# A graph layer with attention mix and experts: the mix of a block spread over two blocks, the experts taken in pairs

**Profiler page.** One profiled execution on the slowest core, in us unless ns is written; L12 is line 12 of the kernel. 1 busy time (PEld: TensorE's weight loads), 2 busy tenths in 40 slices (PEclk: granted clock), 3 DMA queues, 4 the chain that ended last, 5 costly groups with the idle time before them and its releaser, 6 DMA issues.

```text
span 4293.0 us, 89964 instructions
## 1 busy us (share of the span) xinstructions
PE 3800.8 (89%) x27204; PEld 3081.5 (72%) x27205; DVE 2535.8 (59%) x8946; ACT 1196.0 (28%) x3161; POOL 3077.1 (72%) x3315
## 2 busy tenths in 40 slices
PE   5968888888887888878878999999999999999999
PEld 4856565565665655655657888888888888888888
DVE  8855555555555555555555666666666666666664
ACT  2521111001111110111013444444444444444444
POOL 3347777777777777777776777777777777777773
PEclk9988999989999989999998999999999999999999
DMA  4154444444444444444443444444444443444442
GB/s 155 47 192 129 134 125 133 132 125 132 132 127 133 129 127 133 126 132 133 126 131 101 118 119 116 119 119 116 118 119 116 118 119 115 119 118 115 120 118 63
DMA packets 269256, 525.71 MB, mean 122 GB/s; under 512 B 62088, under 2 KB 168080, under 8 KB 269200
## 3 DMA queue, kind: packets, MB, share of 16 engines
q0 software_dynamic: 150144, 410.19, 33.8%
q1 hardware_dynamic: 119056, 114.93, 8.1%
HBM read 471.66 MB, written 53.22 MB: 122 GB/s over the span
## 4 chain that ended last, share of the span: by engine, by line
PE 56%; DMA 15%; POOL 8%; DVE 7%; issue 7%; ACT 4%; SPq 1%; DVEq 1%; ACTq 0%; POOLq 0%
PE bank L1320 55%; DMA gs<-h_d,src_row 15%; POOL gs L571 8%; ACT L732 1%; ACT bank L732 1%; PE bank L1342 1%; DVE ss L1098 1%; DVE w L1222 1%; ACT w L735 1%; DVE rstd L752 1%; DVE rstd L751 1%; DVE rstd L753 1%; DVE st L760 1%; DVEq L1098 0%; DVE u L1258 0%
## 5 line engine op out<-in xcount | busy, mean ns | idle before, releaser
L571 POOL DMA_INDIRECT gs<-h_d,src_row x3126 | 2995.1, 958 | 995.5 <-issue 551.6
L1320 PE MATMUL bank<-gs,ss 128*128 128x256 f32 x7028 | 1922.7, 406 | 297.1 <-DMA gs<-h_d,src_row 290.2
L1320 PEld LDWEIGHTS bank<-gs,ss 128*128 128x128 f32 x7028 | 1283.9, 197 | 723.1 <-DMA gs<-h_d,src_row 536.1
L1098 DVE TENSOR_SCALAR ss<-iw,dst_all,ew_all 128x128 f32<-128x128 f32 x3514 | 986.5, 356 | 654.3 <-PE bank L1320 626.7
L732 ACT ACTIVATE bank<-bank,eb1c 128x128 f32<-128x128 f32 x1616 | 450.3, 341 | 630.7 <-PE bank L1320 619.4
L1320 PE MATMUL bank<-experts,w 128*128 128x256 f16 x4848 | 587.9, 273 | 27.4 <-DVE w L1222 27.3
L1320 PE MATMUL bank<-w,experts 128*128 128x128 f16 x9696 | 607.7, 219 | 0.0
L1320 PEld LDWEIGHTS bank<-w,experts 128*128 128x128 f16 x9696 | 571.9, 98 | 40.1 <-issue 16.6
L1222 DVE SCALAR_TENSOR_TENSOR w<-bank,w 128x512 f16<-128x512 f32 x404 | 277.8, 688 | 472.5 <-ACT w L735 469.1
L1320 PEld LDWEIGHTS bank<-experts,w 128*128 128x128 f16 x4848 | 459.1, 98 | 91.2 <-issue 29.0
L1216 DVE SCALAR_TENSOR_TENSOR u<-bank,mask_c,u 128x256 f32<-128x256 f32 x404 | 192.5, 476 | 90.2 <-PE bank L1320 88.1
(11 more groups left out here) (272 smaller groups left out, 3000.0 us busy)
## 6 DMA issues: line engine op xcount, KB each, us to landing
gs<-h_d,src_row POOLq DMA_INDIRECT x3126, 2.8
hself<-self_d SPq DMA_DIRECT2D x100, 128.0 KB
ew_in<-in_eW SPq DMA_DIRECT2D x49, 168.0 KB, 3.0
out<-u SPq DMA_DIRECT2D x51, 128.0 KB, 1.7
u<-xn_d SPq DMA_DIRECT2D x50, 128.0 KB, 3.5
h_d<-u SPq DMA_DIRECT2D x50, 128.0 KB, 2.1
self_d<-u SPq DMA_DIRECT2D x50, 128.0 KB, 2.8
u<-x_d SPq DMA_DIRECT2D x50, 128.0 KB
```

The source lines that it names most:

```text
L571: pool.indirect_dma_start(gs[:, n, :], None, table[:, :], bass.IndirectOffsetOnAxis(ap=src_row[:, c:c + 1], axis=0), element_offset=P * D) ...
L1098: m = dve.tensor_scalar(ss[:, u % S_SLOTS, :], iw[:, :], dst_all[:, c], ew_all[:, c], ALU.is_equal, ALU.mult)
L1320: return pe.matmul(out_ap, lhsT, rhs, start=first, stop=last, **kw)
```

**Starting point.**

- median of 3 executions: 4295.57 us (4293.42 to 4296.72)
- the profiled execution, own time: 4294.74 us
- its span: 4293.0 us
- TensorE busy: 3800.8 us (89%)
- VectorE busy: 2535.8 us (59%)
- ScalarE busy: 1196.0 us (28%)
- GpSimd busy: 3077.1 us (72%)
- DMA, mean over the span: 122 GB/s
- chain that ended last: TensorE 56%, DMA 15%, GpSimd 8%, VectorE 7%, issue 7%

**Reference program.**

```python
xn = layernorm(x)
# two graph convolutions on xn (this is _block, twice), then a projection
h   = layernorm(x) @ W.T
msg = h[src] * norm[:, None]                 # one gathered row per edge
x   = x + relu(segment_sum(msg, dst) + b)
gnn = x @ Wp.T + bp
# the mix: linear attention on xn, then two products
Q, K = elu(xn @ Wq) + 1, elu(xn @ Wk) + 1
msg = layernorm(attention(Q, K, xn @ Wv) @ Wm)
mix = xn + layernorm(relu(concat(xn, msg) @ W1) @ W2)
x   = x + gnn + mix
# the experts: top 2 of 8, all eight computed and masked
z   = layernorm(x)
mask = one_hot(top_k(z @ Wg + bg, 2)).sum(-2)
out = x + sum_e mask[:, e] * (gelu(z @ W1[e] + b1[e]) @ W2[e] + b2[e])
```

**Patch.** Layer 1: TensorE takes the messages of a block in four steps of eight (the last with twelve), not in eight of four. Up to its product with `wm` the mix of block w still runs in window w; its normalisation, the half of the hidden product that needs it, the ReLU, the product with `w2` and the last normalisation run in window w + 1. The half of the hidden product that needs only `xT` comes at the end of window w. The first window is without work of a block before it, and what is left of the last block stands behind the loop.

Layer 2: experts are taken two per step, an output product two experts behind its hidden product; window w holds experts 2 to 7 of block w - 2 and 0 and 1 of block w - 1. The first two windows run without experts; before, the kernel ran a blank block there and stored two blocks of rows that nobody reads. The sum over the experts begins from `u4`, and the product with the experts' biases is added after the fourth expert.

```diff
         def expert_of(w, k):
-            return (w, k + LATE) if k < NE - LATE else (w + 1, k - (NE - LATE))
+            return (w - 2, k + EARLY) if k < NE - EARLY else (w - 1, k - (NE - EARLY))
 ...
 # TensorE, layer 1: the new order
+            def window1(w, first=False, last=False):
+                uses = LAST_USES if last else USES
                 pe.wait_ge(s["acc_read"], w)
                 pe.wait_ge(s["self_in"], 16 * (w + 1))
                 mm(acc, ident[:, :], hself[:, :], True, True).then_inc(s["self_used"], 1)
-                for k in range(PIECES):
+                for d in range(PARTS_L1):
+                    messages(0, w, 2 * d, uses)
+                    messages(0, w, 2 * d + 1, uses)
+                    if d == PARTS_L1 - 1 and not last:
+                        messages(0, w, GROUPS - 1, uses)
+                    if d == 0:
 ...
+                        next_h_turn(w)
+                        if not first:
+                            norm_turn(w - 1)
+                    if d == 1:
+                        next_h(w)
+                        if not first:
+                            norm_rows(w - 1)
 ...
+                    if d == 2:
 ...
                         flip(5, u8, s["msg_tp"])
+                        if not first:
+                            rest_rows(w - 1)
+                    if d == 3:
 ...
                         by_rows(4, mT, wm, s["m_ps"])
 ...
+                        hidden_part(w, True)
 ...
             window1(W - 1, last=True)
+            next_h_turn(W)
+            next_h(W)
+            norm_turn(W - 1)
+            norm_rows(W - 1)
+            rest_rows(W - 1)
-            pe.sem_inc(s["y_ps"], 2 + LATE)
-            pe.sem_inc(s["hid_ps"], LATE)
             pe.wait_ge(s["ew_low"], W)
             pe.wait_ge(s["h2_done"], W + 1)
             over(1)
 # VectorE, the end of layer 1
             window1(W - 1, last=True)
+            tc = Chain(dve, s["dve_links"], ch.n + L1_FIRST, L1_LINKS, W - 1)
+            acc_rows(W - 1)
+            x1_rows(W - 1)
+            layer_norm(dve, tc, (u5[:, :], u3[:, :]))[0].then_inc(s["z1_done"], 1)
+            for k in range(1, 4):
+                scatter_group(W * USES, k, 0)
+            dve.wait_ge(s["m_ps"], W)
+            dve.wait_ge(s["mn_tp"], W - 1)
+            layer_norm(dve, tc, (wide(4), u7[:, :]))[0].then_inc(s["mn_done"], 1)
+            rest_rows(tc, W - 1)
 ...
-            dve.memset(u3[:, :], 0.0).then_inc(s["x2_done"], 1)
-            dve.memset(u8[:, :], 0.0).then_inc(s["blank_set"], 1)
-            dve.memset(mask_c[:, :], 0.0).then_inc(s["blank_set"], 1)
-            for part in nT_part:
-                dve.memset(part[:, :, :], 0.0).then_inc(s["blank_set"], 1)
-            dve.wait_ge(s["blank_set"], 4)
 ...
             over(1)
 # TensorE, layer 2: the new order
+            def window2(w, msgs=True, last=False, epilogue=True, experts=True):
+                n = w - 1
 ...
+                for d in range(PAIRS):
+                    if msgs:
+                        messages(1, w, 2 * d, uses)
+                        messages(1, w, 2 * d + 1, uses)
+                        if d == PAIRS - 1 and not last:
+                            messages(1, w, GROUPS - 1, uses)
 ...
+                    for k in (2 * d, 2 * d + 1):
+                        if experts:
+                            expert_out(*expert_of(w, k - 2))
+                        if epilogue if k >= NE - EARLY else experts:
+                            hidden(*expert_of(w, k))
 ...
-            with pe.Fori(0, W - 1) as w:
+            window2(0, epilogue=False, experts=False)
+            window2(1, experts=False)
+            window2(2)
+            with pe.Fori(3, W - 1) as w:
                 window2(w)
             window2(W - 1, last=True)
             window2(W, msgs=False)
```

More of the change, by code:

```diff
@@ L31 @@
 PIECES = 8
+PARTS_L1 = 4
 OWN = U * PIECES - 1
@@ L398, in _ @@
             sp.dma_start(hself[:, :], rows(self1_d, 1)).then_inc(s["self_in"], 16)
[L399 to L402, removed]
+            def window1(w, first=False, last=False):
+                before, here, after, after2, piece = w * P - P, w * P, (w + 1) * P, (w + 2) * P, w * EW_STEP
+                if not isinstance(w, int):
+                    before, here, after, after2, piece = (sp.snap(v) for v in (before, here, after, after2, piece))
                 sp.wait_ge(s["ew_low"], w)
@@ L406, in window1 @@
                 sp.dma_start(hself[:, :], self1_d[bass.ds(after2, P), :]).then_inc(s["self_in"], 16)
-                sp.wait_ge(s["r_done"], w)
+                if not first:
+                    sp.wait_ge(s["x1_done"], w)
+                    sp.dma_start(x1_d[bass.ds(before, P), :], u5[:, :]).then_inc(s["x1_out"], 16)
                 sp.dma_start(u2[:, :], x[bass.ds(here, P), :]).then_inc(s["x_again"], 16)
-                sp.wait_ge(s["xn1_tp"], w + 1)
-                sp.wait_ge(s["xn_kept"], w + 1)
-                sp.dma_start(u1[:, :], xn_d[bass.ds(after, P), :]).then_inc(s["xn_in"], 16)
+                if not last:
+                    sp.wait_ge(s["xn1_tp"], w + 1)
+                    sp.wait_ge(s["xn_kept"], w + 1)
+                    sp.dma_start(u1[:, :], xn_d[bass.ds(after, P), :]).then_inc(s["xn_in"], 16)
                 sp.wait_ge(s["h2_done"], w + 1)
@@ L459, in _, with next_rows @@
[L459 to L464, removed]
+            sp.dma_start(u2[:, :], rows(r_d, 1)).then_inc(s["r_in"], 16)
+            def next_rows(w):
+                here, after = (w * P, (w + 1) * P) if isinstance(w, int) else (sp.snap(w * P), sp.snap(w * P + P))
+                sp.wait_ge(s["acc2_read"], w)
+                sp.dma_start(hself[:, :], self2_d[bass.ds(after, P), :]).then_inc(s["self2_in"], 16)
+                sp.wait_ge(s["x2_done"], w)
+                sp.dma_start(u1[:, :], x1_d[bass.ds(here, P), :]).then_inc(s["x1_in"], 16)
+                return after
@@ new lines, in next_rest, with out_tile @@
+            def next_rest(w, after):
+                sp.wait_ge(s["x3_done"], w)
+                sp.dma_start(u2[:, :], r_d[bass.ds(after, P), :]).then_inc(s["r_in"], 16)
+            def out_tile(n):
+                to = (n + 2) * P if isinstance(n, int) else sp.snap(n * P + 2 * P)
+                sp.wait_ge(s["facc"], (NE + 1) * (n + 1))
+                sp.dma_start(out[bass.ds(to, P), :], u8[:, :]).then_inc(s["out_stored"], 16)
+            for w in (1, 2):
+                next_rest(w, next_rows(w))
@@ L467, in _ @@
+            with sp.Fori(3, W) as w:
+                after = next_rows(w)
+                out_tile(w - 3)
+                next_rest(w, after)
+            for n in (W - 3, W - 2, W - 1):
+                out_tile(n)
+            sp.wait_ge(s["out_stored"], 16 * W)
+            sp.wait_ge(s["self2_in"], 16 * W)
+            sp.wait_ge(s["x1_in"], 16 * W)
+            sp.wait_ge(s["r_in"], 16 * W)
         @block.gpsimd
@@ L697, in _ @@
[L697 to L701, removed]
+            window1(0, first=True)
+            with act.Fori(1, W) as w:
+                window1(w)
             next_h(W)
             next_h_scaled(W)
+            norm_turned(W - 1)
+            relu_rows(W - 1)
@@ L738, in _, with gelu @@
-            with act.Fori(0, W) as w:
+            def gelu(w, k):
+                n, e = expert_of(w, k)
+                g = NE * n + e
+                act.wait_ge(s["hid_ps"], g + 1)
+                for j in range(HBLK):
+                    act.activation(hid[e % 2][:, j, :], hid[e % 2][:, j, :], ACT.Gelu,
+                                   scale=1.0 / (Z_UP * W_UP), bias=eb1c[:, e, j:j + 1]).then_inc(s["gelu_done"], 1)
+                if not isinstance(n, int) or g > 1:
+                    act.wait_ge(s["y_ps"], g - 1)
+                act.wait_ge(s["gelu_done"], HBLK * (g + 1))
+                act.activation(hT_part[e % 2][0][:, :, :], hid[e % 2], ACT.Copy,
+                               scale=H_UP).then_inc(s["h_high"], 1)
@@ L739, in _ @@
+            window2(1, experts=False)
+            window2(2)
+            with act.Fori(3, W + 1) as w:
                 window2(w)
-            window2(W)
             window2(W + 1, epilogue=False)
@@ L1181, in window1 @@
-                tc.link(y_ins)
-                if not last:
-                    scatter_group(v_next, 4, at_next)
-                tc.link(dve.tensor_tensor(t_c[1][:, :], t_c[1][:, :], vec[:, 3, :], ALU.mult))
-                dve.wait_ge(s["r_out"], 16 * w)
-                dve.tensor_tensor(u6[:, :], t_c[1][:, :], t_c[0][:, :], ALU.add).then_inc(s["r_done"], 1)
-                assert tc.n == tc.per + (LN_LINKS if last else 0), tc.n
-            with dve.Fori(0, W - 1) as w:
+                if not first:
+                    acc_rows(w - 1)
+                    scatter_group(v, 1, at, uses)
+                    x1_rows(w - 1)
+                    scatter_group(v, 2, at, uses)
+                    dve.wait_ge(s["m_ps"], w)
```

(141 more changed lines are left out.)

455 lines of the change are left out of this document (192 added, 263 removed).

**Predicted.** The prediction took GpSimd's gather issue to bound both layers, with zero steady-state change; 4295.6 + 10 (between layers) + 12 (behind the last message) = 4318 us, rounded down to 4317 for fewer stalls, range 4299 to 4331 us.

**Effect.** Run time stayed within half a per cent, up by 0.46%.

The kernel after takes 4315.48 us (median of 8 executions, 4312.31 to 4316.04), the kernel before 4295.72 us on the same chips (8 executions, 4289.39 to 4299.40). The ratio is 1.0046, with a 95% interval of 1.0035 to 1.0057: slower by 20 us. The profiled execution of after has a span of 4312.9 us, 19.9 us more than that of before.

The account below looks back on a forecast made before the run.

Parts of the forecast that it names:

- the steady state: Gather-paced windows of both layers: larger message groups and fewer switches give TensorE idle time but change the time by zero.
- the tail: Behind layer 2's last message: 16 hidden and 18 output products instead of 12 and 14, 12 us more, fewer stalls.
- GpSimd paces both layers: Both layers' windows: GpSimd's gather issues set the pace, so no window shortens; 32 gathers still take about 40 us.
- the way to the other side: Layer 1 gathers: 0.019 us excess each from VectorE's old order; vanishing gives 29 us, 4288 us; over 0.2% faster: chance 0.15.
- The overflow step of layer 2: Between the layers: 11 to 12 us more serial work, about 1 us back from memsets; layer 2 starts and ends 10 us later.
- The dummy experts: Start of layer 2: the 12 dummy experts removed ran under the gathers, so dropping them returns nothing.

**Why the prediction was right, and where its terms were not.**

The change made the kernel 20 us slower, and the main cause is what it leaves to do behind the last message of layer 2: 68.4 us instead of 48.1. These 20.3 us are the whole difference of the two profiled executions (19.9 us); what the change does ahead of the last message sums to -0.4. With layer 2 of the change alone the kernel took 24 us more than before, with layer 1 alone 3 us less (0.9993 of the time before, no difference that can be told). I forecast 4317 us and 4315.5 were measured, but the closeness is luck: two terms were wrong, the steady state by 11 us and the tail by 8, and nearly cancelled.

**GpSimd paces both layers, so fewer switches on TensorE shorten no window.** Right. In 500 us of layer 2 GpSimd issues 400 gathers before and 398 after, busy time and 0.30 us per issue filling both. In both kernels no gather but that of layer 2's overflow step waits for longer than 0.35 us once its layer has begun. With a third of each expert product left out, TensorE had a quarter fewer instructions and GpSimd still issued 396.

**The steady state is worth zero.** Wrong by some 11 us in favour of the change. The gathers of layer 1 ended 17.0 us earlier, those of layer 2 took 8.2 us longer, and TensorE ended 2.7 us closer behind the last one. A gather takes 0.95 us, but up to 1.41 us if VectorE runs one of certain operations on 128x256 elements from SBUF to SBUF as it starts; the loss is the time from 0.12 us into the gather to the end of the operation. The new order moves these operations against the gathers: the one that closes a convolution started 0.07 us behind a gather and made it 0.25 us longer, and now starts at 0.58 us and costs 0.08. This operation accounts for 9.4 of the 17 us won (12.0 us of delay before, 2.6 after), and the scaling of the self rows, which the change moved ahead of a gather's start, for 7.5 of the 8 lost. I had named the first as the way to the other side, with 29 us; 17 came.

Over all gathers of 0.97 us and more, the time above 0.945 us is 32.6 us in layer 1 before and 15.5 after, in layer 2 5.8 and 14.0. It goes with each layer's own order: 17.1 us with the new layer 1 alone, 13.6 us with the new layer 2 alone. Shorter operations lower it: in layer 1 of the kernel before, reading one tensor instead of two took it from 32.6 to 22.6 us and the kernel to 0.9976 of its time. I had expected under 6 us there, since I took the second operand for the cause; a 0.29 us operation with one operand holds GpSimd up too. With the scaling of the self rows shortened in the same way, from 0.47 to 0.34 us, the time did not move (4315.32 us).

The Trainium skill, "SBUF — State Buffer", section "SBUF: two separate sides", says that VectorE and GpSimd share a pair of ports under "an exclusive lock, not a bandwidth split": a GpSimd operation, or a VectorE operation in a two-port mode or with two SBUF inputs (with two inputs only against a GpSimd operation that reads SBUF), has the pair for its whole instruction if it starts first, and the other fully blocks. The trace agrees in that the wait lasts until the operation ends: two operations that start 0.17 us ahead of a gather and end 0.30 and 0.17 us into it make it 0.18 and 0.04 us longer. By the starts in the rows the first does not win, though: an operation that started 0.07 us behind a gather still lengthened it by 0.37 us, and one that starts 0.33 us into it costs it next to nothing. When within its 0.95 us a gather uses the ports, no row shows. An operation with one tensor input lengthens a gather too, which the page allows in a two-port mode; no row shows the mode.

**The overflow step of layer 2 comes 10 us later.** Right as a stage: from the last gather of layer 1 to the overflow gather 28.7 us before and 39.8 after, 11.1 us more. Its two parts were both larger than forecast: the last block's product with `w2` starts 25.9 us behind the last gather instead of 11.9, 14 us more where I had 11 to 12, and 3 us come back, from a faster product and the missing memsets, where I had 1. But that the stream of layer 2 starts and ends 10 us later did not follow: layer 1 had gained more, and the overflow gather is issued 6.0 us earlier than before.

**Behind the last message come 12 us more, with fewer stalls.** The products were counted right and the stalls had the wrong sign: the term measured 20.3 us. Four hidden and four output products more are 11.9 us by the 1.51 and 1.47 us of their rows, but the rows overlap; from start to start they are 1.34 and 1.31 us, so some 10 us. The rest are pauses of TensorE, 12.1 us in after and 6.7 before, some 3 us of products at a lower granted clock behind them, and 1 to 2 us of small products. Two of the pauses, 3.0 and 2.7 us, come from ScalarE's order: it copies the turned rows and the mask, which TensorE issues last in a step, ahead of the next GELU. In the loop eight messages, 3.6 us together, cover that; in the last two windows there are none. With the GELUs first in these two windows alone, 60.9 us stood behind the last message, 7.5 us less than in after, and the kernel took 1.0022 times the time before instead of 1.0046, a gain of 10 us. I had counted products and read the depth of the pipeline as fewer stalls, though no message stood between the steps any more.

**The dummy experts return nothing.** Right as far as the runs show: they ran under gathers that GpSimd paced, and the last message ended at the same time in both kernels to within 0.5 us. No run removed them alone.

What stays open: why a VectorE operation holds a gather up only at that moment of it, why other operations between SBUF tensors do not, why TensorE ends 2.7 us closer behind the last gather, and the pause of 2.8 us behind the gate product of the tail, which no run took away.

**What to carry to other kernels.**

Find the engine that is never without work when its fixed gaps are counted, not the one with the highest busy share: here it was GpSimd at 76%, with TensorE at 99% beside it. Once the pace is set elsewhere, a deeper pipeline is paid for at its ends: count what stands behind the last item, and look there for the waits that the loop's other work had covered. An engine that issues in a steady stream can lose time to nothing but the phase of another engine's work: compare the durations of single issues, not only their number. An end without that work may need its own order; moving two GELUs in the last two windows gave back half of the loss.

**What was not expected of the hardware.**

An indirect gather's issue on GpSimd, 0.95 us, was lengthened to 1.31 us by one VectorE operation of 0.42 us that started 0.07 us behind it, and left at 0.95 us by most others. What counted was whether one of five operations between SBUF tensors was running 0.12 us into the issue; operations that read PSUM at that moment cost 0.003 us (mean of 405). Over a layer this made 6 to 33 us, by nothing but the moment at which the operations ran. TensorE, idle for 3.0 us, took 2.21 us for the next output product instead of 1.47, with a granted clock of 0.62 over 4.5 us; behind another pause of 2.7 us, at 4293.90, the clock stayed at 1.00.
